# Expert-choice stages: a second array for the odd experts, slot masks with the tile innermost, probability parts on GpSimd

### What is the reference?

```python
logits = xf @ Wr + br
Sm = softmax(logits, axis=-1)
G_t, idx_t = top_k(Sm.T, k)                  # k = 2048 / 8 = 256 tokens for each expert
G, idx = G_t.T, idx_t.T
tokens = xf[idx]
mid = silu(einsum('keh,ehf->kef', tokens, W_up[group]) + b_up[group])   # 341 wide, two experts to a group
out = einsum('kef,efh->keh', mid, W_down) + b_down
y = zeros_like(xf).at[idx].add(G[..., None] * out)
```

### What was edited?

The z and x arrays in DRAM get another order of tokens: token row p * 16 + n for partition p and tile n, where it was n * 128 + p, so that a partition's tiles are contiguous. There are two x arrays: one starts as X, the other as zeros, spread from a zeroed row of SBUF. Even experts add into the first, odd experts into the second, each waiting only for its own array; y has four buffers instead of two. At the end SyncE reloads X from the first array, and then GpSimd issues a transfer of the second that accumulates into X. The mask has the tile as its innermost axis, with a table of slot numbers of the mask's own shape, and TensorE reads it with a stride of 16 elements. The parts of the probability are made on GpSimd in the first block.

```diff
--- before.py
+++ after.py
@@ -2036,6 +2036,7 @@
 UNROLL = 3
 AHEAD = 4
 GATHERS = 5
+YRING = 4
 
 
 def expert_choice_ffn(nc, stage, X, ident, reloaded, args):
@@ -2062,7 +2063,7 @@
         earlier = sb("earlier", [P, P])
         numbers = sb("numbers", [P, TILES, 2])
         iota = sb("iota", [P, P])
-        iota_bf = sb("iota_bf", [P, P], BF16)
+        slots_bf = sb("slots_bf", [P, P, TILES], BF16)
         wu = sb("wu", [P, E // 2, FF])
         bu = sb("bu", [P, E // 2, len(FT)])
         wd = sb("wd", [P, E, len(FT), DM])
@@ -2091,20 +2092,21 @@
         slot = sb("slot", [P, P])
         slotT = sb("slotT", [P, TILES, E])
         second = sb("second", [P, TILES, E])
-        place = sb("place", [P, TILES, E], BF16)
+        place = sb("place", [P, E, TILES], BF16)
         parts = sb("parts", [P, TILES, E, 5], BF16)
         rows = sb("rows", [P, TILES, E, HALVES, 5], BF16)
         rest = sb("rest", [P, TILES, E])
-        hot = sb("hot", [P, 2, TILES, P], BF16)
+        hot = sb("hot", [P, 2, P, TILES], BF16)
         sums = sb("sums", [P, HALVES, 5])
         token = sb("token", [P, E, HALVES], I32)
         weight = sb("weight", [P, E, HALVES])
         xg = sb("xg", [P, GATHERS, HALVES, DM])
         xgT = sb("xgT", [P, 2, CAP])
         midT = sb("midT", [P, 2, len(FT), CAP])
-        y = sb("y", [P, 2, HALVES, DM])
+        y = sb("y", [P, YRING, HALVES, DM])
+        nought = sb("nought", [P, DM])
         z_d = nc.dram_tensor(f"{stage}_z", [BATCH * SEQ, DM], F32)
-        x_d = nc.dram_tensor(f"{stage}_x", [BATCH * SEQ, DM], F32)
+        x_d = [nc.dram_tensor(f"{stage}_x{i}", [BATCH * SEQ, DM], F32) for i in range(2)]
         ps_x = [ps(f"ps_x{i}", [P, CT, P]) for i in range(2)]
         ps_l = ps("ps_l", [P, 512])
         ps_h = ps("ps_h", [P, HALVES, 5])
@@ -2115,8 +2117,8 @@
         ps_lt = ps_l[:, 0:TILES * E].rearrange("p (n e) -> p n e", e=E)
         ps_xa, ps_xb = (t[:].rearrange("p t c -> p (t c)") for t in ps_x)
         S = semaphores(nc, stage, ALL_LN_SEMS + """cleared loaded weights stored step exps shifted_logits probs V
-            counted summed bits hot picked sums tokens xg_T xgT up mid down
-            weighed y added """ + " ".join(f"gather{i}" for i in range(GATHERS)))
+            counted summed bits hot picked sums tokens slots_set parts xg_T xgT up mid down
+            weighed y added0 added1 reread """ + " ".join(f"gather{i}" for i in range(GATHERS)))
 
 
 
@@ -2141,14 +2143,17 @@
                 for t, (f, m) in enumerate(FT):
                     large.append((wd[0:m, :, t, :], args["W_down"][:, f:f + m, :].rearrange("e f n -> f e n")))
                     large.append((bu[0:m, :, t:t + 1], args["b_up"][:, f:f + m, :].rearrange("g f a -> f g a")))
-                large.append((x_d[:, :].rearrange("(n p) c -> p n c", p=P), X[:]))
+                large.append((x_d[0][:, :].rearrange("(p n) c -> p n c", p=P), X[:]))
+                large.append((x_d[1][:, :].rearrange("(p n) c -> p n c", p=P),
+                              nought[:, None, :].to_broadcast([P, TILES, DM])))
+                sp.wait_ge(S["cleared"], 3)
                 for dst, src in large:
                     with nc.allow_non_contiguous_dma(reason="biases, one value to a partition"):
                         sp.dma_start(dst, src).then_inc(S["weights"], 16)
 
                 for c in range(CHUNKS):
                     sp.wait_ge(S["xn"], c + 1)
-                    dst = z_d[c * CHUNK:(c + 1) * CHUNK, :].rearrange("(n p) c -> p n c", p=P)
+                    dst = z_d[:, :].rearrange("(p n) c -> p n c", p=P)[:, c * CT:(c + 1) * CT, :]
                     sp.dma_start(dst, B["xn"][:, c * CT:(c + 1) * CT, :]).then_inc(S["stored"], 16)
                 sp.wait_ge(S["stored"], 16 * CHUNKS)
                 sp.wait_ge(S["weights"], 16 * len(large))
@@ -2159,7 +2164,20 @@
                 nc.gpsimd.memset(B["mhalf"][:], -0.5).then_inc(S["cleared"], 1)
                 pool.wait_ge(S["cleared"], 1)
                 nc.gpsimd.memset(ones[:], 1.0).then_inc(S["cleared"], 1)
+                nc.gpsimd.memset(nought[:], 0.0).then_inc(S["cleared"], 1)
                 pool_rstd_all(nc, pool, S, B)
+                pool.wait_ge(S["loaded"], 16 * SMALL)
+                nc.gpsimd.tensor_scalar(slots_bf[:], iota[:, :, None].to_broadcast([P, P, TILES]), 0.0, None, ALU.add
+                                        ).then_inc(S["slots_set"], 1)
+                nc.gpsimd.tensor_copy(parts[:, :, :, 0:2], numbers[:, :, None, :].to_broadcast([P, TILES, E, 2]))
+                pool.wait_ge(S["probs"], 1)
+                nc.gpsimd.tensor_copy(parts[:, :, :, 2], prob[:]).then_inc(S["parts"], 1)
+                pool.wait_ge(S["parts"], 1)
+                nc.gpsimd.tensor_tensor(rest[:], prob[:], parts[:, :, :, 2], ALU.subtract).then_inc(S["parts"], 1)
+                pool.wait_ge(S["parts"], 2)
+                nc.gpsimd.tensor_copy(parts[:, :, :, 3], rest[:]).then_inc(S["parts"], 1)
+                pool.wait_ge(S["parts"], 3)
+                nc.gpsimd.tensor_tensor(parts[:, :, :, 4], rest[:], parts[:, :, :, 3], ALU.subtract).then_inc(S["parts"], 1)
 
             @block.scalar
             def _(act):
@@ -2199,7 +2217,6 @@
                 link(nc.vector.tensor_reduce(red[:], prob[:], AX.X, ALU.add))
                 link(nc.vector.reciprocal(red[:], red[:]))
                 nc.vector.tensor_tensor(prob[:], prob[:], wide(red), ALU.mult).then_inc(S["probs"], 1)
-                link(nc.vector.tensor_copy(iota_bf[:], iota[:]))
                 dve.wait_ge(S["V"], 1)
                 link(nc.vector.tensor_copy(V[:], ps_xa[:, 0:P]))
 
@@ -2265,17 +2282,12 @@
 
                 nc.vector.scalar_tensor_tensor(slot[:], run[:], ps_l[:, 2:3], gt[:], ALU.add, ALU.mult).then_inc(S["counted"], 1)
 
-                nc.vector.tensor_copy(parts[:, :, :, 0:2], numbers[:, :, None, :].to_broadcast([P, TILES, E, 2]))
-                link(nc.vector.tensor_copy(parts[:, :, :, 2], prob[:]))
-                link(nc.vector.tensor_tensor(rest[:], prob[:], parts[:, :, :, 2], ALU.subtract))
-                link(nc.vector.tensor_copy(parts[:, :, :, 3], rest[:]))
-                link(nc.vector.tensor_tensor(parts[:, :, :, 4], rest[:], parts[:, :, :, 3], ALU.subtract))
-
-
+                dve.wait_ge(S["parts"], 4)
                 dve.wait_ge(S["V"], 2)
                 link(nc.vector.tensor_copy(flat(slotT), ps_xa[:, P:2 * P]))
                 link(nc.vector.tensor_scalar(second[:], slotT[:], float(P), None, ALU.is_gt))
-                nc.vector.scalar_tensor_tensor(place[:], second[:], -float(P), slotT[:], ALU.mult, ALU.add)
+                nc.vector.scalar_tensor_tensor(place[:].rearrange("p e n -> p n e"), second[:], -float(P), slotT[:], ALU.mult,
+                                               ALU.add)
                 five = second[:, :, :, None].to_broadcast([P, TILES, E, 5])
                 link(nc.vector.tensor_tensor(rows[:, :, :, 1, :], parts[:], five, ALU.mult))
                 nc.vector.tensor_tensor(rows[:, :, :, 0, :], parts[:], rows[:, :, :, 1, :], ALU.subtract)
@@ -2287,15 +2299,17 @@
         def dve_hot(dve, e):
 
             wait_if(dve, S["picked"], e - 1)
-            nc.vector.tensor_tensor(hot[:, e % 2], iota_bf[:, None, :].to_broadcast([P, TILES, P]),
-                                    place[:, :, e:e + 1].to_broadcast([P, TILES, P]), ALU.is_equal).then_inc(S["hot"], 1)
+            if e == 0:
+                dve.wait_ge(S["slots_set"], 1)
+            nc.vector.tensor_tensor(hot[:, e % 2], slots_bf[:], place[:, e:e + 1, :].to_broadcast([P, P, TILES]), ALU.is_equal
+                                    ).then_inc(S["hot"], 1)
 
         def dve_tokens(dve, e):
             dve.wait_ge(S["picked"], e + 1)
             wait_if(dve, S["tokens"], 2 * e)
             nc.vector.tensor_copy(sums[:], ps_h[:]).then_inc(S["sums"], 1)
             dve.wait_ge(S["sums"], e + 1)
-            nc.vector.scalar_tensor_tensor(token[:, e, :], sums[:, :, 0], float(P), sums[:, :, 1], ALU.mult, ALU.add
+            nc.vector.scalar_tensor_tensor(token[:, e, :], sums[:, :, 1], float(TILES), sums[:, :, 0], ALU.mult, ALU.add
                                            ).then_inc(S["tokens"], 1)
             nc.vector.tensor_reduce(weight[:, e, :], sums[:, :, 2:5], AX.X, ALU.add).then_inc(S["tokens"], 1)
 
@@ -2303,7 +2317,7 @@
             wait_if(pe, S["sums"], e)
             pe.wait_ge(S["hot"], e + 1)
             for n in range(TILES):
-                mm = nc.tensor.matmul(ps_h[:].rearrange("p h n -> p (h n)"), hot[:, e % 2, n, :],
+                mm = nc.tensor.matmul(ps_h[:].rearrange("p h n -> p (h n)"), hot[:, e % 2, :, n],
                                       rows[:, n, e, :, :].rearrange("p h n -> p (h n)"), start=n == 0, stop=n == TILES - 1)
             mm.then_inc(S["picked"], 1)
 
@@ -2349,10 +2363,10 @@
             scaled.then_inc(S["weighed"], 1)
             dve.wait_ge(S["weighed"], e + 1)
```

(20 more changed lines are left out.)

### What did one profiled run look like?

How to read it: one execution, slowest core, us unless ns; L and a number is a source line. 1 busy time by engine, 2 the same in 40 slices (tenths; PEclk the granted TensorE clock), 3 DMA queues, 4 the chain that set the end, 5 groups by cost and what they waited for, 6 DMA issues and landing times. The chain is left out here.

```text
span 1621.2 us, 28725 instructions
## 1 busy us (share of the span) xinstructions
PE 1258.2 (78%) x8808; PEld 811.7 (50%) x8808; DVE 1004.7 (62%) x3462; ACT 691.5 (43%) x1587; POOL 504.7 (31%) x730
## 2 busy tenths in 40 slices
PE   7899884362799999734429987899984788779998
PEld 5677663251355555433416653566652343356665
DVE  5877766633588887666217651676664776167676
ACT  6787870021677777301103554322221475522221
POOL 4544331272356655504624543000003330010000
PEclk9999995585699999856755997899995699889999
DMA  3000004022899999330254310000005431000001
GB/s 124 1 1 0 1 1 123 11 33 36 249 281 275 274 263 270 87 94 17 33 112 121 102 43 7 11 20 19 19 15 106 102 91 43 2 16 20 19 19 36
DMA packets 143339, 125.56 MB, mean 77 GB/s; under 512 B 12355, under 2 KB 137622, under 8 KB 143222
## 3 DMA queue, kind: packets, MB, share of 16 engines
q1 hardware_dynamic: 137590, 119.91, 27.6%
q0 software_dynamic: 5632, 4.20, 1.9%
HBM read 68.17 MB, written 54.00 MB: 75 GB/s over the span
## 5 line engine op out<-in xcount | busy, mean ns | idle before, releaser
L1590 DVE TENSOR_REDUCE a_nmax<-a_ps_n 128x2 f32<-128x512 f32 (+1 forms) x256 | 150.3, 619 | 75.1 <-PE a_ps_n L1396 42.3
L1904 ACT ACTIVATE f_act_h<-f_ps_a 128x512 f32<-128x512 f32 x136 | 81.2, 597 | 270.0 <-PE f_ps_a L1876 270.0
L1926 DVE SCALAR_TENSOR_TENSOR X<-f_ps_y,f_gate,X 128x128 f32<-128x128 f32 x544 | 153.1, 344 | 43.9 <-PE f_ps_y L1888 42.2
L1888 PEld LDWEIGHTS f_ps_y<-f_w,f_hT 128*128 128x128 f32 x1088 | 143.1, 193 | 74.3 <-issue 60.8
L1524 ACT ACTIVATE a_pT<-a_ps_w 128x512 f32<-128x512 f32 (+1 forms) x256 | 134.2, 545 | 99.0 <-PE a_ps_w L1381 97.6
L1170 POOL TENSOR_SCALAR a_sneg<-a_sneg,a_nmax 128x256 f32<-128x256 f32 x128 | 125.7, 984 | 99.1 <-DVE a_nmax L1080 99.0
L1888 PE MATMUL f_ps_y<-f_w,f_hT 128*128 128x128 f32 x1088 | 145.2, 277 | 9.9 <-DVE f_hT L1918 9.9
L1876 PE MATMUL f_ps_a<-f_zT,f_w 128*128 128x512 f32 x272 | 143.1, 609 | 0.0
L1877 PE MATMUL f_ps_b<-f_zT,f_w 128*128 128x512 f32 x272 | 141.4, 602 | 0.0
L1918 DVE TENSOR_TENSOR f_hT<-f_ps_b,f_act_h 128x512 f32<-128x512 f32 x136 | 94.1, 692 | 75.2 <-PE f_ps_b L1877 64.2
L1080 DVE CUSTOM_DVE_ANT_0 a_sneg<-a_ps_n,a_shifted 128x256 f32<-128x256 f32 x256 | 97.9, 420 | 44.9 <-PE a_ps_n L757 44.2
(11 more groups left out here) (326 smaller groups left out, 2780.2 us busy)
## 6 DMA issues: line engine op xcount, KB each, us to landing
a_scr<-a_psb SPq DMA_DIRECT2D x64, 514.0 KB, 6.1
a_shifted<-a_scr SPq DMA_DIRECT2D x64, 512.0 KB, 7.1
f_w<-in_experts SPq DMA_DIRECT2D x34, 192.0 KB, 2.4
a_stacks<-a_hi SPq DMA_DIRECT2D x32, 192.0 KB, 2.3
a_qT<-a_stacks SPq DMA_DIRECT2D x32, 192.0 KB, 3.3
a_kT<-a_stacks SPq DMA_DIRECT2D x32, 192.0 KB, 4.1
a_stacks<-a_mid SPq DMA_DIRECT2D x32, 128.0 KB, 1.9
f_wd<-in_W_down SPq DMA_DIRECT2D x4, 512.0 KB
```

What stands on the lines that cost most here:

```text
L1590: nc.vector.tensor_reduce(pair_columns(nmax[:, b % 2, it, :], quad, s), scores_bank(b, n)[:, :, 0:keys_of(it)], AX.X, ALU.max, negate=True ...
L1888: mm = nc.tensor.matmul(ps_y[c % 2][:, t, :], hT[:, c % 2, t * P:(t + 1) * P], w[:, k, 2, :], start=True, stop=True)
L1926: added = nc.vector.scalar_tensor_tensor(x, ps_y[c % 2][:, t, :], gate[:, c * CT + t, bass.ds(e + k, 1)], x, ALU.mult, ALU.add)
```

### How long did it take before?

| quantity | value |
|---|---|
| median of 3 runs | 1631.19 us (1627.57 to 1643.37) |
| the profiled execution's own time | 1623.01 us |
| its span | 1621.2 us, mean granted clock 0.85 |
| PE busy | 1258.2 us, 78% |
| DVE busy | 1004.7 us, 62% |
| ACT busy | 691.5 us, 43% |
| POOL busy | 504.7 us, 31% |
| second block of stage f0, first mask to X landed | 304.9 to 387.8 us |
| second block of stage f1, the last reload issued | 815.4 us |

### Faster or slower?

Run time went down by 0.57%.

| | before | after |
|---|---|---|
| median of 20 runs each | 1628.8 us | 1621.4 us (1608.97 to 1629.27) |
| ratio to the kernel before, 95% interval | | 0.9943 (0.992 to 0.9967) |
| the profiled execution's own time | 1623.01 us | 1616.29 us |
| its span, mean granted clock | 1621.2 us, 0.85 | 1614.0 us, 0.853 |
| f0, its first statistics to those of the next stage | 144.9 us | 143.2 us |

The kernel is 0.6% faster. The two changed stages are 5.3 us shorter together, and the profiled spans differ by 7.2 us. The rest lies outside them: +0.7 us ahead of f0, +1.7 us between f0 and f1, and -4.3 us behind f1, where neither kernel differs.

A forecast was written before the change was run, and what follows sets the result against it. GpSimd's issues of gathers and scatter-adds, and each scatter-add's wait for the one before, set the stage. Savings of 14.5 us less 5.3 gave net 9 us in the first stage, about 8 in the second: 17 off 1631, 1614 us (1602 to 1628).

The forecast's parts named there:

- parts off VectorE: Ahead of the first stage's second block: moving the probabilities' parts from VectorE to GpSimd saves about 1 us.
- masks at half their length: Before the first token number: two masks, 4.49 us, take about half with a contiguous innermost axis, 2.2 us.
- issues of GpSimd no longer stretched by masks: First gathers and scatters in the first stage: shorter masks give back about 4 us of GpSimd's stretched issues.
- waits between scatter-adds: Tail of a stage: two arrays remove three GpSimd waits of 2.43 us, about 7.3 us a stage.
- the end of the stage: After the last scatter-add: even reload, then accumulating transfer, take 11.5 us for 6.2, a loss of 5.3 us.
- the rate of the scatter-adds: Stage end, opposing case: 1 MB accumulating transfer takes 39 us, each stage loses about 21 us, time 1673 us.

### Why the direction and the range were right and the size was not

f0 and f1 are the two changed stages; X is the tokens in SBUF, which the next stage needs. From 1631 us the prediction expected 1614, 17 us less, in a range of 1602 to 1628; measured were 1621.4 against 1628.8 us, 7.4 us less. The direction came out, but the range held partly by its width, since any gain from 3 to 29 us lay in it: net, 9 us were forecast for f0 and 8 for f1, and the traces show 1.7 and 3.7.

**What was foreseen, and came.** The prediction took GpSimd's issues and waits as the limit of the stage's second block and expected 14.5 us of saving in f0: parts off VectorE 1, masks at half their length 2.2, issues of GpSimd no longer stretched by masks 4, waits between scatter-adds 7.3. In the trace the slots reach the first mask 0.8 us sooner, the first gather follows 1.9 us sooner, the first scatter-add another 2.3 us, and the scatter-adds take 10.5 us less: 15.5 us. With one array put back the scatter-adds took 6.5 us more in f0, so of the 10.5 us the waits were 6.5, against 7.3 predicted, and 4.0 were left. Those are the issues: from the first scatter-add on, GpSimd's 24 took 38.4 us before and 34.2 us in the kernel with one array. With the 2.3 us that is 6.3 us for the issues where 4 were predicted. The prediction had set a stretched gather of 3.01 us against 1.56 us, which is what a late scatter-add takes; an undisturbed gather takes 0.94 us. A mask went from 2.28 to 1.22 us, once both inputs had a step of one along the innermost axis. The Trainium skill, VectorE: DVE Perf Modes, section "Mode 2×_1P", ties the doubled rate to 16-bit operands with a step of one, and the traces agree.

**The step that was missing: what GpSimd's new work does to VectorE.** The sum had no term for the table of slot numbers. GpSimd writes it, 5.39 us, just as VectorE normalises the last tokens, and these four instructions took 6.11 us where they took 1.12. The table started 0.05 us ahead of them, and the first of the four alone took 5.42 us, until the table was done. The router, the probabilities and the whole search follow from them: 3.6 us in f0 and 3.7 in f1. With the table on ScalarE, 1.88 us, they took 1.21 us, and the two stages 6.1 us less. With the table still on GpSimd but during the search, another instruction of VectorE was held, 2.83 us for three elements, and the search took 2.6 us more in each stage. The counting instructions, with one tensor as input and an accumulator, kept their 0.34 us in that kernel; the one that was held has two tensors in SBUF as inputs. The Trainium skill, SBUF — State Buffer, section "Who interferes with whom", says that GpSimd shares a pair of SBUF ports with VectorE, and that against a VectorE instruction in a two-port mode the one that issues first keeps the pair for its whole instruction and the other is blocked, not slowed. The traces agree for the normalisations. For a VectorE instruction with two inputs in SBUF the section says only that it contends with GpSimd's reads; the trace shows such a one held for 2.6 us but done 1.7 us before the table, and the next of its kind not held at all (0.20 us), and why is open. The prediction used this contention in one direction, VectorE's masks against GpSimd's issues, and not in the other.

**The term that was mis-sized: the end of the stage.** The prediction took a loss of 5.3 us: 11.5 us from the last scatter-add to X complete, where SyncE's reload had taken 6.2 us from its issue. The 11.5 us were about right: the accumulating transfer was issued 3.95 us after the end of the last scatter-add's issue (2.5 expected) and landed 8.0 us later (9 estimated, 39 if it had run at the rate of the scatter-adds), 12 us in all. Counted from the same instant the old reload was complete after 8 us, so X comes 4 us later. But the stretch from the last issue to the next stage's first statistics grew by 10.2 us in f0 (9.3 to 19.6) and by 6.3 in f1 (8.4 to 14.8). The rest is the barrier between the stages, which the prediction had left out. Before, SyncE reloaded X, its drain did not wait for the landing, and the attention stage behind f0 did its preparation, 5.3 us, beside the transfer. In both traces that stage's first statistics come 6.1 us after the barrier (383.1 to 389.16 and 382.1 to 388.19 us), and before the change the reload had landed 1.3 us ahead of them: it cost nothing in f0, where the barrier alone counts. Now GpSimd issues the last transfer, its drain took 9.34 us, until 1.3 us after the landing, and the preparation starts only then. With a plain transfer in its place the drain was still 6.6 us when GpSimd issued it, and with SyncE as the issuer the end of f0 was 11.3 us. Behind f1 there was less preparation to overlap (after the change the statistics come 1.2 us after the barrier), and the loss is near what was predicted.

**The main cause of the outcome.** The second array lost more at the end of a stage than it saved between the scatter-adds: 6.5 against 10.2 us in f0, 5.7 against 7.6 in f1. With one array alone put back the stages took 5.4 us less and the kernel 1610.6 us, ratio 0.9892 (0.9853 to 0.9931) against 0.9943 (0.992 to 0.9967) for the change. It is the end that loses, not the split: with two arrays and the last transfer plain and issued by SyncE, a kernel that leaves the odd experts' sums out of X, the stages took 267.0 us, 8.8 us less than with one array. The table's stall took back more: moving the table to ScalarE gave the stages 6.1 us, and 7.9 us where one array was put back too. So the stages' 15.5 + 13.8 = 29.3 us of saving became 5.3: less 16.6 for the ends, less 7.3 for the stall, less 0.1 for the search. Without the 12.2 us of waits that the second array saved, 17.0 us of saving remain. By their places they belong to the mask with the tile innermost and to the parts off VectorE; no run put the mask, the parts, the order of the tokens or the four buffers of y back alone, so their shares are read from the stretches and not shown by an edit. With one array and the table on ScalarE the two stages took 267.8 us against 286.5 before, and the kernel 1609.8 us, ratio 0.9873 (0.9837 to 0.9909).

**What stays open.** The stages alone explain 5.3 us of the change's 7.4 in the medians, and the 6.1 us that moving the table to ScalarE saved in the stages did not show as a better ratio (0.994, 0.9915 to 0.9965). Nor did the 7.9 us of the same move with one array, 1609.8 against 1610.6 us. The stretch behind f1, which no kernel changes, took between 794.9 and 812.2 us in the eight traces. The views of the attention stage there show how: its duration goes with the granted clock while VectorE's work stays the same. Four answers, of the kernels after, before, with one array, and with SyncE's plain transfer (us, PE busy, PEld, DVE, ACT, POOL, clock, DMA share, GB/s):

```profile
819.08:1004.30 185.22, 144.81 (x1744) 94.01 (x1744) 90.37 (x216) 79.62 (x203) 82.91 (x210) 0.79 0.32 77
```

```profile
821.99:1010.07 188.08, 149.35 (x1744) 96.77 (x1744) 90.52 (x217) 79.55 (x203) 82.78 (x210) 0.75 0.31 76
```

```profile
810.00:1000.85 190.85, 152.10 (x1744) 98.19 (x1744) 90.53 (x216) 79.61 (x203) 82.76 (x210) 0.74 0.31 75
```

```profile
804.14:999.96 195.82, 157.05 (x1744) 99.66 (x1744) 90.50 (x217) 79.59 (x203) 82.70 (x210) 0.72 0.30 73
```

In the eight traces this stage took 185.2 and 188.1 us (clock 0.79 and 0.75) in the two kernels that start it after 819 us, and 190.3 to 195.8 us (0.72 to 0.75) in the six that start it before 815 us. So a part of what is saved ahead may be given back there. But among the six an earlier start does not go with a lower clock (190.3 us at 0.75 for a start at 805.1, 194.4 us at 0.72 for one at 812.2), each is a single execution, and whether the earlier start is the reason was not tested. Nor was another way of bringing the odd experts' sums into X: every kernel that has them in X and two arrays pays for GpSimd's transfer.

### What carries over to other kernels?

Before work is moved to an idle GpSimd, look in the trace at what VectorE does in the same microseconds: a 5.39 us table cost 3.6 us because four short instructions of VectorE stood beside it, and the idle ScalarE wrote it in 1.88 us. When accesses are split over two buffers, count where the waits really were: here only three of seven, since gathers filled the others. And where it can be avoided, the last transfer before a barrier should not be GpSimd's, because the barrier then holds the preparation of the next stage until 1.3 to 1.4 us after it has landed. A loss at such an end is counted to what the next stage waits for, and not only to the landing of the data.

### What did the runs show of the hardware that was not expected?

- GpSimd's drain at the end of a block lasted until 1.3 to 1.4 us after its own last transfer had landed (a drain of 9.34 us for a landing of 8.0, 6.6 us for 5.2). It was so for scatter-adds too: 1.3 us before the change and with one array, 1.4 us in the kernel where SyncE issued the last transfer. SyncE's lasted 0.13 us beside a transfer of 5.2 us.
- An accumulating transfer of 1 MB from DRAM into SBUF landed in 8.0 us, the plain one in 5.2 from the same engine and 4.8 from SyncE. The plain reload also fell from 6.2 us, with its issue from 0.79 to 0.32 us, when each partition's 16 rows became contiguous in DRAM.
- Reading the mask with a stride of 16 elements made TensorE's weight loads longer: 104 ns before and 164 ns after in the median. The granted clock was 0.50, the lower of its two levels, at the first masks in both kernels. VectorE waited 4.0 us in all for these matmuls, 0.8 us before; from the first mask to the first gather 1.92 us were saved where two masks became 2.13 us shorter, so little of that wait can have been on the path there.
- The last scatter-add in f0, issued while the even array was being reloaded, landed 5.2 us after its issue began, the one ahead of it 4.0 us. Where no reload ran beside it, before the change and with one array, it had landed by 3.4 and 3.3 us. That the reload delayed it was not tested by itself.
